# A decoder layer on eight cores: the first chunk's time shares moved from weights to inputs, and its gated input prepared in two parts

## The diff under test

For the first chunk alone, ScalarE writes the normed input times the share of now for keys, values and receptance, and VectorE adds the input before times the share of before; TensorE then multiplies these mixed inputs by the unscaled weights. The scaled weights are still made, for the later chunks, at other places of the lists. The decay difference takes the decay in as it is formed, the product of bonus and values goes from GpSimd to VectorE, some preparation goes the other way, and the second chunk's input is loaded ahead of the receptance weights. The first chunk's input, gate and preactivation are computed in two parts of sixteen steps in banks of their own; the second part's last gate matmuls, its tanh, its product and its preactivation are placed in steps 0 to 4. The norm's four semaphores become one.

```diff
...
+EARLY = 16
+PARTS = FIRST.steps // EARLY
...
+        x_now, x_mix = (sb(n, [P, 3, H, FIRST.n]) for n in ("x_now", "x_mix"))
...
-            return (ps_a, ps_f, ps_gu[0])[i] if s.c == 0 else ps_a
+            return (ps_x, ps_gu[0], ps_gu[1])[i] if s.c == 0 else ps_a
...
+        def first_xnT(h):
+            return (ps_a, ps_f)[h][:, 0:FIRST.n]
...
+        def recurrence_bank(s, g):
+            return ps_rec[g // EARLY if s is FIRST else 1 - s.p]
+        def part_bank(part):
+            return (ps_f, ps_x)[part]
+        def part_tokens(part):
+            return slice(part * EARLY * B, (part + 1) * EARLY * B)
...
+        def weighted(eng, s):
+            wait(eng, s_exp, 3 * s.c + 2)
+            wait(eng, s_kvr[1], s.c + 1)
+            eng.tensor_tensor(hb(bvseg[s.set][:, :, :, 1:s.seg]), hb(bseg[s.set][:, :, :, 1:s.seg]),
+                              hb(vseg[s.set][:, :, :, 1:s.seg]), ALU.mult).then_inc(s_bv, 1)
...
             weight("wv", wv, wv_d)
+            load_x(CHUNKS[1])
             weight("wr", wr, wr_d)
-            load_x(CHUNKS[1])
...
-                (rstd, FIRST, 0), (mix_weights_r, True), (mix_weights_r, False), (rstd, SECOND, 0),
-                (weigh, FIRST), (numerator, pool, FIRST), (gate_y, FIRST),
+                (rstd, FIRST, 0), (retention_decay,), (mix_weights_before, 0), (rstd, SECOND, 0), (norm1, pool, SECOND),
+                (numerator, pool, FIRST), (gate_y, FIRST),
...
+                (mix_weights_before, 1), (mix_weights_r, True), (mix_weights_r, False),
...
+            def evac_first(h):
+                act.wait_ge(pe_xnT, h + 1)
+                act.activation(xnT[:, h, B:B + FIRST.n], first_xnT(h), ACT.Copy).then_inc(s_xnT, 1)
+                scaled_first(0, h)
+            def scaled_first(i, h):
+                act.activation(x_now[:, i, h], first_xnT(h), ACT.Copy, scale=cols[:, 2 + i, h:h + 1])\
+                    .then_inc(s_x_now, 1)
...
             def exp_decay(s):
-                if s.c == 0:
-                    act.wait_ge(s_wdec, 1)
                 wait(act, s_dif[0], s.c + 1)
...
+            def evac_inp(s, part=PARTS - 1):
+                wait(act, pe_inp, in_parts(s, part))
+                w, bank = (part_tokens(part), part_bank(part)) if s is FIRST else (slice(0, s.n), ps_x)
                 for h in range(H):
-                    last = act.activation(inp[s.p][:, h, 0:s.n], halves(ps_x, s)[:, h], ACT.Identity,
+                    last = act.activation(inp[s.p][:, h, w], halves(bank, s)[:, h, w], ACT.Identity,
                                           bias=cols[:, 5, h:h + 1])
                 last.then_inc(s_inp, 1)
...
+            def evac_gate(s, part=PARTS - 1):
+                wait(act, pe_gate, in_parts(s, part))
+                w, bank = (part_tokens(part), part_bank(part)) if s is FIRST else (slice(0, s.n), ps_x)
                 for h in range(H):
-                    last = act.activation(tau[s.p][:, h, 0:s.n], halves(ps_x, s)[:, h], ACT.Tanh,
+                    last = act.activation(tau[s.p][:, h, w], halves(bank, s)[:, h, w], ACT.Tanh,
...
-                (mix_weights_now, 0), (evac_norm, FIRST), (mix_weights_now, 1), (evac_k, FIRST),
-                (exp_decay, FIRST), (evac_v, FIRST), (exp_key, FIRST), (exp_bonus, FIRST), (denominator, FIRST),
-                (evac_norm, SECOND), (evac_r, FIRST), (one_more, FIRST), (square_ctx, FIRST),
+                (evac_first, 0), (evac_first, 1), (scaled_first, 1, 0), (scaled_first, 1, 1), (scaled_first, 2, 0),
+                (scaled_first, 2, 1), (mix_weights_now, 0), (evac_k, FIRST), (mix_weights_now, 1),
+                (exp_key, FIRST), (exp_decay, FIRST), (exp_bonus, FIRST), (evac_v, FIRST), (evac_norm, SECOND),
+                (denominator, FIRST), (evac_r, FIRST), (one_more, FIRST), (square_ctx, FIRST),
             ] + [(weight_sum, *mj) for mj in SUM_START] + [
-                (evac_k, SECOND), (evac_inp, FIRST), (evac_gate, FIRST),
+                (evac_k, SECOND), (evac_inp, FIRST, 0), (evac_inp, FIRST, 1), (evac_gate, FIRST, 0),
...
                 (20, silu_tanh, 3), (28, quantise_h, 0), (28, quantise_h, 1), (29, evac_hq, 0), (30, evac_hq, 1),
-            ], once=weight_pieces(weight_sum, SUM_AT, SUM_SCALAR) + weight_pieces(round_weights, ROUND_AT), end=[
+            ], once=[(0, evac_gate, FIRST, 1)] + weight_pieces(weight_sum, SUM_AT, SUM_SCALAR)
...
+            def mixed_first(i):
                 dve.wait_ge(s_unmix, 1)
-                dve.wait_ge(ld_w[("wk", "wv")[i]], 16)
                 for h in range(H):
-                    last = dve.tensor_scalar(w_before[i][:, h], (wk, wv)[i][:, h], unmix[:, i, h:h + 1], None, ALU.mult)
-                last.then_inc(s_w_before[i], 1)
+                    dve.wait_ge(s_xnT, h + 1)
+                    dve.wait_ge(s_x_now, H * i + h + 1)
+                    dve.scalar_tensor_tensor(out=x_mix[:, i, h], in0=xnT[:, h, 0:FIRST.n], scalar=unmix[:, i, h:h + 1],
+                                             in1=x_now[:, i, h], op0=ALU.mult, op1=ALU.add).then_inc(s_x_mix, 1)
...
+            def decay_difference(s):
+                dve.wait_ge(s_wdec, 1)
+                wait(dve, s_o, s.c + 1)
+                for h in range(H):
+                    last = dve.scalar_tensor_tensor(out=dif[0][s.set][:, h], in0=oseg[s.set][:, h, :, 0:s.steps],
+                                                    scalar=wdec[:, h:h + 1], in1=oseg[s.set][:, h, :, 1:s.seg],
+                                                    op0=ALU.add, op1=ALU.subtract)
+                last.then_inc(s_dif[0], 1)
...
+            def retained(s, part=PARTS - 1):
                 wait(dve, pe_xn2T, s.c + 1)
...
-                                  by_tb(rseg[s.set][:, :, :, 1:s.seg]), ALU.mult).then_inc(s_ret, 1)
+                t = slice(part * EARLY, (part + 1) * EARLY) if s is FIRST else slice(0, s.steps)
+                dve.tensor_tensor(tokens(ret[s.p], s)[:, :, t],
+                                  ps_x[:, 0:H * s.n].rearrange("p (h t b) -> p h t b", h=H, b=B)[:, :, t],
+                                  by_tb(rseg[s.set][:, :, :, 1:s.seg])[:, :, t], ALU.mult).then_inc(s_ret, 1)
...
-                (stats1, FIRST), (unmixed,), (norm1, dve, FIRST), (mix_weights_before, 0), (constants,),
-                (mix_weights_before, 1), (retention_decay,), (stats1, SECOND), (scan_max, FIRST),
-                (difference, dve, FIRST, 0), (difference, dve, FIRST, 1), (difference, dve, FIRST, 2),
-                (norm1, dve, SECOND), (scan_q, FIRST), (bonus_q, FIRST), (scan_p, FIRST), (bonus_p, FIRST),
-                (reciprocal, FIRST, 0), (quotient, dve, FIRST), (retention, FIRST), (residual1, FIRST),
-                (stats2, FIRST), (norm2, dve, FIRST), (retained, FIRST), (recurrence_weights, 0),
-                (recurrence_weights, 1), (recurrence_weights, 2), (recurrence_weights, 3), (gated_inp, dve, FIRST),
+                (stats1, FIRST), (unmixed,), (norm1, dve, FIRST), (constants,), (mixed_first, 0), (mixed_first, 1),
+                (stats1, SECOND), (mixed_first, 2), (scan_max, FIRST), (difference, dve, FIRST, 1),
+                (decay_difference, FIRST), (difference, dve, FIRST, 2), (scan_q, FIRST), (bonus_q, FIRST),
+                (weighted, dve, FIRST), (scan_p, FIRST), (bonus_p, FIRST), (reciprocal, FIRST, 0),
+                (quotient, dve, FIRST), (retention, FIRST), (recurrence_weights, 0), (residual1, FIRST),
+                (stats2, FIRST), (recurrence_weights, 1), (norm2, dve, FIRST), (recurrence_weights, 2),
+                (retained, FIRST, 0), (retained, FIRST, 1), (recurrence_weights, 3), (gated_inp, dve, FIRST, 0),
                 (fill, 0),
...
-                (9, weight_totals, 0, 2), (15, weight_scales, 0, 2),
+                (2, gated_inp, dve, FIRST, 1), (9, weight_totals, 0, 2), (15, weight_scales, 0, 2),
...
+            def first_kvr(i):
+                pe.wait_ge(ld_w[("wk", "wv", "wr")[i]], 16)
+                for k in range(H):
+                    pe.wait_ge(s_x_mix, H * i + k + 1)
+                    for m in range(H):
+                        last = pe.matmul(halves(kvr_bank(FIRST, i), FIRST)[:, m],
+                                         (wk, wv, wr)[i][:, k, m * P:(m + 1) * P], x_mix[:, i, k],
+                                         start=(k == 0 and m == 0), stop=(k == H - 1), skip_group_check=True)
+                last.then_inc(pe_kvr[i], 1)
...
+            def project_part(dst, w, src, part, m, start=None):
+                t = part_tokens(part)
+                for k in range(H):
+                    last = pe.matmul(halves(dst, FIRST)[:, m, t], w[:, k, m * P:(m + 1) * P], src[FIRST.p][:, k, t],
+                                     start=(k == 0) if start is None else start and k == 0, stop=start is None and k == H - 1,
+                                     skip_group_check=start is not None)
+                return last
+            def inp_part(part):
```

(121 more changed lines are left out.)

65 lines of the change are left out of this document (21 added, 44 removed).

## The computation

```python
# three parts, each x = x + part(layernorm(x)); x is (32, 128, 256)
# 1. attention (RWKV): token shift, three projections, a stable scan over time
xx = concatenate([zeros, x[:, :-1]], axis=1)
xk = x * time_mix_k + xx * (1.0 - time_mix_k)      # likewise xv, xr
k, v, r = xk @ W_key.T, xv @ W_value.T, xr @ W_receptance.T
# per step: no = max(o, u + k); y = (A p + Bc v) / (A q + Bc); (p, q, o) updated
out = (sigmoid(r) * wkv) @ W_output.T
# 2. gated recurrence over the context, q = layernorm(x), k = v = ctx
def step(carry, xs):
    r, state = carry
    qt, kt, vt = xs
    r = decay * r + kt * vt
    retained = (qt * r).reshape(B, D)
    inp = retained @ Wi.T + bi
    gate = sigmoid(inp @ Wg.T + bg)
    blended = gate * state + (1.0 - gate) * inp
    state = tanh(blended @ A.T + inp @ Bm.T)
    return (r, state), state @ Wo.T + bo
# 3. feed-forward of 1024 with ternary weights and 8-bit activations
```

## The kernel as it stood

| what | value |
|---|---|
| median time | 172.67 us |
| time of the profiled execution | 172.56 us |
| its span on the slowest core | 170.7 us (cores 169.4 to 170.7) |
| busy: PE, DVE, ACT, POOL | 155.0, 125.0, 81.8, 54.7 us |
| granted TensorE clock | 0.9 or more in each of 40 slices |
| first tanh of the loop starts | 30.23 us |
| work behind the last step starts | about 154.6 us |

### Its profile

How to read it: one execution, slowest core, us unless ns; L and a number is a source line. 1 busy time by engine, 2 the same in 40 slices (tenths; PEclk the granted TensorE clock), 3 DMA queues, 4 the chain that set the end, 5 groups by cost and what they waited for, 6 DMA issues and landing times.

```text
span 170.7 us, 5741 instructions; the slowest of 8 cores (169.4 to 170.7 us)
## 1 busy us (share of the span) xinstructions
PE 155.0 (91%) x2269; PEld 121.7 (71%) x2269; DVE 125.0 (73%) x532; ACT 81.8 (48%) x294; POOL 54.7 (32%) x136
## 2 busy tenths in 40 slices
PE   0498967999999998999999999999999999999883
PEld 0397736678689987887999799668985676556442
DVE  4637865789897588999996899696765457654493
ACT  3406902577266777654533854322462433147241
POOL 4152520622434649754173743230203100000300
PEclk9999999999999999999999999999999999999999
DMA  4999970000000000000000000000000000000000
GB/s 52 276 311 335 342 255 4 2 4 0 6 0 4 2 4 4 0 4 2 4 0 6 4 0 4 31 4 0 6 0 4 6 4 31 0 6 17 14 4 31
DMA packets 3339, 7.59 MB, mean 44 GB/s; under 512 B 496, under 2 KB 1648, under 8 KB 2928
## 3 DMA queue, kind: packets, MB, share of 16 engines
q1 hardware_dynamic: 3312, 7.22, 13.8%
HBM read 6.69 MB, written 0.52 MB: 42 GB/s over the span
## 4 chain that ended last, share of the span: by engine, by line
PE 69%; DVE 17%; ACT 5%; issue 4%; DMA 3%; SPq 0%; POOL 0%; DVEq 0%; ACTq 0%
PE ps_rec L1121 18%; PE ps_rec L1142 14%; PE ps_a L1184 9%; PE ps_rec L1147 8%; PE ps_x L1160 4%; PE ps_rec L1234 4%; DMA wk<-in_wk 3%; PE ps_gu L1276 2%; PE ps_f L1166 2%; DVE gs_hi L759 2%; PE ps_f L1184 2%; PE ps_x L1316 2%; DVE gs_lo L763 1%; PE ps_x L1166 1%; DVE rec L938 1%
## 5 line engine op out<-in xcount | busy, mean ns | idle before, releaser
L1121 PE MATMUL ps_rec<-warm 128*128 128x512 f16 (+2 forms) x237 | 65.0, 346 | 0.0
L569 ACT ACTIVATE ps_ring<-ps_rec 128x8 f32<-128x8 f32 x127 | 20.6, 162 | 61.1 <-PE ps_rec L1147 57.6
L1142 PEld LDWEIGHTS ps_rec<-gs_hi,a_hi 128*128 128x128 f16 x508 | 31.7, 96 | 19.7 <-DVE gs_hi L759 16.1
L1142 PE MATMUL ps_rec<-gs_hi,a_hi 128*128 128x4 f16 x508 | 42.8, 169 | 1.6 <-DVE gs_hi L759 1.3
L1142 PE MATMUL ps_rec<-gs_hi,a_lo 128*128 128x4 f16 x508 | 41.4, 167 | 0.0
L759 DVE SCALAR_TENSOR_TENSOR gs_hi<-tau,ps_ring 128x8 f16<-128x8 f32 x127 | 21.2, 167 | 21.9 <-ACT ps_ring L569 20.6
L1142 PEld LDWEIGHTS ps_rec<-gs_hi,a_lo 128*128 128x128 f16 x508 | 32.8, 97 | 0.1
L1147 PE MATMUL ps_rec<-gs_lo,a_hi 128*128 128x4 f16 x508 | 32.7, 169 | 0.0
L763 DVE TENSOR_TENSOR_SCAN gs_lo<-ps_ring,gs_hi 128x24 f16<-128x24 f32 x127 | 26.2, 207 | 4.3
L1121 PEld LDWEIGHTS ps_rec<-warm 128*128 128x128 f16 x237 | 20.3, 96 | 7.6
L1147 PEld LDWEIGHTS ps_rec<-gs_lo,a_hi 128*128 128x128 f16 x508 | 21.2, 97 | 0.0
(11 more groups left out here) (189 smaller groups left out, 273.8 us busy)
## 6 DMA issues: line engine op xcount, KB each, us to landing
w_in<-in_gate SPq DMA_DIRECT2D x1, 1024.0 KB, 10.0
w_in<-in_up SPq DMA_DIRECT2D x1, 1024.0 KB, 12.5
w_in<-in_down SPq DMA_DIRECT2D x1, 1024.0 KB, 14.7
xin<-in_x SPq DMA_DIRECT2D x4, 128.0 KB, 9.8
cin<-in_ctx SPq DMA_DIRECT2D x1, 512.0 KB, 6.9
out<-ot SPq DMA_DIRECT2D x4, 128.0 KB, 1.7
wk<-in_wk SPq DMA_DIRECT2D x1, 256.0 KB, 4.4
wv<-in_wv SPq DMA_DIRECT2D x1, 256.0 KB, 5.0
```

The costliest lines, as they stand in the source:

```text
L569: act.activation(state, halves(ps_rec[s.p], s)[:, :, k * B:(k + 1) * B], ACT.Tanh, scale=1.0 / PRE_SCALE).then_inc(s_state, 1)
L1121: pe.matmul(spare[:, 0:w], warm[:, 0:P], warm[:, 0:w], start=not add, stop=True, skip_group_check=add)
L1142: pe.matmul(out(m), w[:, k2, m * P:(m + 1) * P], gs_hi[q][:, :, k2, 2], start=False, stop=False, skip_group_check=True)
```

## Timing with the edit

Change in run time: +4.6%.

The changed kernel takes 180.66 us (median of four runs, 180.55 to 181.14) where the kernel before takes 172.65 (172.67 before a fourth run). The ratio is 1.046, with a 95% interval of 1.0415 to 1.0506. The forecast was 168.0 us.

What follows compares the result with a forecast made beforehand. The prediction took one serial chain before the steps as the bound, the steps behind it staying at 0.97 us each. 172.67 - 2.4 - 2.4 + 0.15 = 168.0 us, 8 times in 10 within 166.9 to 169.5.

Steps and rivals of the forecast that it cites:

- the sum of 168.0 us: Whole kernel: 172.67 us less 2.4 and 2.4 gained before the steps, plus 0.15 within them; faster by over 0.5%: chance 0.95.
- The strongest way to the slower side: Early steps: denser work sharing VectorE and ScalarE pays back all the start gains, 173.0 us; chance of slower 0.02.
- The first term: Head up to the second norm: mixed inputs halve key and value matmuls; norm near 20.7 us instead of 23.11, 2.4 gained.
- the bank was expected at 8.5: First chunk's key projection: keys in their bank near 8.5 us instead of 11.17, first mixed half near 6.6.
- The half microsecond set aside for a weight share: ScalarE, ahead of the key evacuation: a weight share left there (0.91 us) eats about half a microsecond.
- The second term: Second norm to first step: half the tokens cut the 7.1 us chain to 4.7 us, 2.4 us gained.
- The cost of the second part within the steps: Steps 0 to 4: the second part's work replaces filler there, priced at 0 to 0.3 us.
- The limit seen at the gate weights: ScalarE before the first input's evacuation: gate weight sums, eight pieces of 0.40 us, end at 21.5 us, 1 us ahead.

Runs made afterwards that it cites:

- the run of 181.06 us: One run, in a slower state of the chip, of the changed kernel with its two parts undone and 12 fillers instead of 6 in the gap: 181.06 us.

## Afterwards

### Why the prediction was wrong

**The main cause of the measured outcome is TensorE's clock, which the forecast didn't look at.** In the traced execution of the changed kernel the granted clock falls from 1.00 to 0.50 (2.4 to 1.2 GHz) at 22 to 24 us on five cores, and stays at 0.50 for 20.5 to 23.9 us; in every run at least two cores have the mean clock of such a fall (0.942 or less). In one execution a core that fell finished its last step 9.9 us after one that didn't (163.62 and 153.75 us). With six filler matmuls added where TensorE had stood idle for 1.48 us, and nothing else changed, the clock stayed at 1.00 and the kernel took 170.92 us in place of 180.66.

**The step that failed** was a silent one: the sum of 168.0 us put the clock at nothing, as if durations read at full clock would still hold behind the change. That term measured 9.7 us. The strongest way to the slower side was put as a loss to shared VectorE and ScalarE (173.0 us), and no rival named the clock. The signs were in the profile before: filler placed by hand all through the head, and a first projection in which four records took 1.06 us where four like them took 0.61 us later. The change left TensorE idle for 1.48 us ahead of the second norm's transposes (1.24 to 1.25 before), cut the filler behind them from two matmuls to one and that behind the input projection from one to none, and set 64-column matmuls behind.

**How little there was to spare.** With five fillers taken from the kernel before, and no other edit, 3 or 4 of its 8 cores fell and it took 175.17 us. The mixed inputs alone, with the same gap of 1.48 us and the same single filler behind it as in the change, made 2 to 5 cores fall and took 172.59 us; with the gap filled, 171.01 us. So an unfilled gap starts the fall. Idle time summed up doesn't tell the kernels apart: on core 3, from the second norm to the first step, TensorE idled for 2.45 us in the kernel before, where nothing fell, and for 1.82 us in the change. The Trainium skill, in "TensorE: Matmul & The Clock Gate", section "What's actually happening", says that the throttled state is the default and that recent activity of the array releases it. These runs agree, with filler that computes nothing deciding 9.7 us.

**The half-width matmuls make a fall likelier and longer.** With the mixed inputs alone, 29 of 80 cores fell, and a fallen core came back after 6.8 us. With the same projections issued in 64-column pieces ahead of the first step, and the gaps as before, 15 of 16 fell, for 13.7 to 17.1 us in the traced run; in the change it was 20.5 to 23.9 us. Yet with the gap filled, the 64-column matmuls of the whole change started no fall. While the clock is down TensorE shows as busy nearly throughout (13.50 of 13.50 us in the later stretch), so a busy row is no sign that the clock will come back. What the second part within the steps adds to the length wasn't tried by itself.

**The first term, 2.4 us by mixed inputs up to the second norm, was nearly right for the slowest cores.** That norm was expected near 20.7 us and came at 20.4 to 21.0 over the eight cores, from 21.8 to 23.1: 2.1 us for the latest core, 1.5 us on average. On the way one error stayed small against the sum: the keys' evacuation began at 9.37 us where the bank was expected at 8.5, since the first matmul waited for the mixed inputs until 7.28. The half microsecond set aside for a weight share ahead of that evacuation wasn't spent, as ScalarE stood idle for 0.65 us behind it.

**The second term, 2.4 us by halving the chain from norm to first step, was mis-sized.** It took a projection of half the tokens at 0.6 us and measured 1.06 to 1.08 us, nearly the full width's 1.14. Records start about 0.11 us apart at either width (0.89 to 0.92 us for eight of 64 columns, 0.44 to 0.45 for four of 128), which is the pace of the weight loads (eight took 0.97 us before and after). The Trainium skill, in "TensorE: Matmul & The Clock Gate", section "LDWEIGHTS (loading the stationary operand)", ties the time of a weight load to the columns of the weights, which halving the tokens doesn't change; the rows agree. The term measured 0.5 us: from the start of the second norm to the first step it was 7.12 us before and 6.60 on core 3, at full clock, after (20.81 to 27.41). The first step came at 27.4 us there, not 25.4.

**The cost of the second part within the steps, put at 0 to 0.3 us, was 1.0 us.** From step 0 to step 5 the change took 6.06 us (27.41 to 33.47) where the kernel before took 5.07 (29.17 to 34.24). Four of its records take 0.48 us (30.70 to 31.18 on core 3), and what they displace in step 3 is one filler of 376 columns, 0.15 us (31.91 to 32.06 in the kernel before). With the gap filled in both, step 8 started at 36.07 to 36.83 us with the parts and at 35.72 to 36.28 without: what the parts gained ahead of step 0 was more than gone by then.

**The limit seen at the gate weights** (ScalarE's sums end at 21.5 us, 1 us before the input is needed) didn't bind: on core 3 the sums waited for the load until 18.68 us and the second chunk's keys were out at 22.2 us, with the input ready at 23.4.

Summed at full clock, the terms measured 2.1 and 0.5 us gained and 1.0 us lost, 1.6 us, and with the gap filled the kernel is 1.1% quicker than before (0.9892, interval 0.9864 to 0.992), all of it by the mixed inputs. So even with the clock held, the 170.92 us lie above the forecast's 166.9 to 169.5, by the second term and the cost within the steps. The clock turned the gain into a loss of 4.6%.

### What to carry to other kernels

When a change shortens or thins TensorE's work ahead of a serial loop, look at its longest gaps, the filler behind them and the width of the matmuls behind them, and not at the sum of its idle time. Fill the gaps with matmuls that wait for nothing. Where TensorE would have stood idle this costs no time, and here it was worth 9.7 us of 180.66; five more fillers between matmuls that were due cost 0.6 us and gained nothing. Don't split float32 matmuls along the moving columns to shorten a chain unless the rows show that they are bound by columns and not by weight loads. And look at the granted clock core by core before reading any duration: a kernel can be quicker on three cores and slower on the chip.

### What the runs showed of the hardware

- Cores of one execution, with the same program and the same work up to 22 us, part ways: some fall to half clock and some don't, and which ones differs from run to run. The time repeats all the same (180.55 to 181.14 us in five of six runs), because the slowest core decides.
- The lengths of the falls in the head came in few sizes, not in a spread, in the traced executions: 6.8 us in both kernels with 128-column matmuls, 13.7 or 17.1 us with 64-column ones, 20.5 or 23.9 us in the change. Of the other runs only mean clocks are known. They fit these sizes, but for two cores at 0.990 and 0.994 in runs of the mixed inputs alone with the gap filled, and for the run of 181.06 us.
- The same gaps bring down more cores when the matmuls behind them are narrower: 29 of 80 cores with 128 columns, 15 of 16 with 64. With the 1.48 us gap filled, the whole change with its 64-column matmuls had no core under 0.99 in four runs.
- At half clock 64-column records start 0.21 us apart (1.70 us for eight) where it was 0.11 us, though their pace is that of the weight loads: those slow down with the clock too, from 0.97 to 1.83 us for eight.
- The granted clock shows 1.00 from the start of the profile, yet the key projection's eight records took 2.05 us on core 3 and the receptance projection's 1.06 us, 3.5 us later. The early ones ran at the pace of half clock. The quicker pace starts at different times on different cores: in the kernel before, four records turn from 1.06 to 0.61 us behind 11 us on core 3 and behind 13 us on core 2, its slowest. The row is no proof of full clock in the first 10 us.
